# A linear-attention block: the opening part split into pieces over two DMA queues, and a new order of work in the first chunks

## The diff under test

The first keys' product needs only the middle third of the projection weight. That third now comes in four pieces on ScalarE's DMA queue, while the first input chunk comes in four pieces on SyncE's; ScalarE makes the high parts and VectorE the low parts, piece by piece, and TensorE waits for each piece (first_keys), with the four quarters of the first keys in four PSUM banks. The value, query, output and linear-layer weights are loaded and split later (WV, WQ, WX, WF, WE in the orders). The first chunk has an order of its own, ORDER_0, and ORDER_K and ORDER_FIRST are rewritten. Chunks 0 and 2 stack their keys in the tile that queries use later, chunks 1 and 3 in the keys' own. The unneeded last reload of the input is gone. The core of the diff:

```diff
+ORDER_0 = """
+WV KP0. KP1. KP2. KP3. KP0 KP1 KP2 KP3 VP0. VP0 XS VP1. KN VP1 VP2. VP2 VP3. KF0 VP3 KF1
+"""
+
+ORDER_K = """
+KP0. KF2' KV0' KP0 KF3' KV1' WQ0 WX0 KP1. KF4' KV2' KP1 KF5' KV3' WF0 KP2. KF6' KV4' KP2 KF7' KV5' WQ1 WX1 KP3.
+KF8' KV6' KP3 KF9' KV7' WF1 VP0. KF10' KV8' VP0 KF11' KV9' KN XS VP1. KF12' KV10' VP1 KF13' KV11' WQ2 WX2 VP2. KF14'
+KV12' VP2 KF15' KV13' WF2 WQ3 WX3 VP3. KF0 KV14' VP3 KF1 KV15' WF3
+"""
+
 ORDER_FIRST = """
-KP0. KF4' KP0 KV3' KF5' KP1. KV4' KF6' KP1 KV5' KF7' KP2. KV6' KF8' KP2 KV7' KF9' KP3. KV8' KF10'
-KP3 KV9' KF11' QP0. KV10' KF12' QP0 KV11' KF13' KN KV12' KF14' KV13' KF15' KV14' QP1. KV15' QP1 VP0. VP0
-VP1. VP1 WM QP2. QP2 VP2. VP2 XS QP3. QP3 KF0 VP3. KF1 KV0 VP3 KF2 KV1 KF3 KV2 KV3 KF4 KF5 KV4 KF6 KV5
-"""
-
-ORDER_K = """
-KP0. KF4' KP0 KV3' KF5' KP1. KV4' KF6' KP1 KV5' KF7' KP2. KV6' KF8' KV7' KF9' KP2 KV8' KF10' KP3. KV9' KF11'
-KV10' KF12' KP3 KV11' KF13' KV12' KF14' VP0. KV13' KF15' KV14' KN VP0 KV15' VP1. VP1 VP2. VP2 XS KF0
-VP3. KF1 KV0 VP3 KF2 KV1 KF3 KV2
+KP0. KF2' KV0' KP0 KF3' KV1' KP1. KF4' KV2' KP1 KF5' KV3' KP2. KF6' KV4' KP2 KF7' KV5' KP3. KF8' KV6' KP3 KF9' KV7'
+WM QP0. KF10' KV8' QP0 KF11' KV9' KN QP1. KF12' KV10' QP1 KF13' KV11' WE0 VP0. KF14' KV12' VP0 KF15' KV13' WE1 VP1.
+KV14' VP1 KV15' WE2 QP2. QP2 KF0 WE3 VP2. KF1 VP2 KF2 KV0 QP3. KF3 KV1 QP3 KF4 KV2 XS VP3. KF5 KV3 VP3 KF6 KV4 KV5
 """
 
...
+            if kind == "KP" and (b, c) == (0, 0):
+                return (bank_a, bank_y, bank_qf, bank_nm)[i]
...
-            return stack["k"] if s == "q" and n > LAST_Q and n % 2 else stack[s]
+            if s == "k":
+                return stack["q"] if n in (0, 2) else stack["k"]
+            return stack["k"] if n > LAST_Q and n % 2 else stack["q"]
...
-            return 3 if b < 0 or b == 0 and c < CPB - 1 else 0 if b == 0 else 1
+            if b == 0:
+                return 5 if c == 0 else 0 if c == CPB - 1 else 3
+            return 1
...
+            def rows_of_w(w, part):
+
+                return w[:, D * part:D * (part + 1)].rearrange("(k p) n -> p k n", p=P)
...
             for kb in range(KB):
-                sp.dma_start(w_place[kb], wqkv[kb * P:(kb + 1) * P, :]).then_inc(w_loaded[kb], 16)
-                if kb == 1:
-                    load_xt(0)
+                sp.dma_start(xt_f[:, kb, :], xt[0, :, kb, :]).then_inc(xk_loaded[kb], 16)
+            sp.dma_start(bias_qk[:, :], bqk).then_inc(qk_loaded, 16)
             for r in range(3):
-                sp.dma_start(omega_f[DH * r:DH * (r + 1), :], omega).then_inc(S["const_loaded"], 16)
-            sp.dma_start(bias_qk[:, :], bqk).then_inc(S["const_loaded"], 16)
-            sp.dma_start(bias_v16[:, :], bv.partition_broadcast(P)).then_inc(S["const_loaded"], 16)
-            sp.dma_start(bias_out[:, :], bout.partition_broadcast(P)).then_inc(S["const_loaded"], 16)
-            for r in range(2):
-                sp.dma_start(attn[64 * r:64 * (r + 1), :], disha).then_inc(S["const_loaded"], 16)
-            for n, w in ((KB, wout), (KB + 1, wffn)):
-                sp.wait_ge(S["w_ready"], n - KB + 1)
-                sp.dma_start(w_place[n].rearrange("p (k n) -> p k n", k=KB),
-                             w.rearrange("(k p) n -> p k n", p=P)).then_inc(w_loaded[n], 16)
+                sp.dma_start(omega_f[DH * r:DH * (r + 1), :], omega).then_inc(qk_loaded, 16)
+            sp.dma_start(wv_f[:, :, :], rows_of_w(wqkv, 2)).then_inc(wv_loaded, 16)
...
-                elif stack_of(s, n) is stack[s]:
-                    wait(sp, f"{s}f_done", 16 * n)
+                elif s == "q":
+                    wait(sp, "kf_done", 16 * B * CPB if n > LAST_Q else 16 * (CPB - 1))
+                    wait(sp, "qf_done", 16 * n)
                 else:
-                    wait(sp, "kf_done", 16 * B * CPB)
+                    wait(sp, "kf_done", 16 * (n if n >= CPB else n - 1))
...
+                elif kind == "WL":
+                    if kA == 0:
+                        sp.dma_start(wq_f[:, :, :], rows_of_w(wqkv, 0)).then_inc(wq_loaded, 16)
+                        sp.dma_start(wo_f, rows_of_w(wout, 0)).then_inc(wo_loaded, 16)
+                        sp.wait_ge(S["wk_lo"], KB)
+                        sp.dma_start(wf_f, rows_of_w(wffn, 0)).then_inc(wf_loaded, 16)
+                        for r in range(2):
+                            sp.dma_start(attn[64 * r:64 * (r + 1), :], disha).then_inc(disha_loaded, 16)
+                        sp.dma_start(bias_v16[:, :], bv.partition_broadcast(P)).then_inc(bv_loaded, 16)
+                        sp.dma_start(bias_out[:, :], bout.partition_broadcast(P)).then_inc(bo_loaded, 16)
...
-            pe.wait_ge(S["setup"], 1)
-            pe.wait_ge(S["pool_const"], 2)
...
+            def first_keys(bank, i, what):
+
+                for kb in (range(0, KB // 2) if what == "first" else range(KB // 2, KB)):
+                    for s, m, w_sem, x_sem in (("hi", "hi", "wk_hi", "xk_hi"), ("lo", "hi", "wk_lo", "xk_hi"),
+                                               ("hi", "lo", "wk_lo", "xk_lo")):
+                        if i == 0:
+                            wait(pe, w_sem, kb + 1)
+                            wait(pe, x_sem, kb + 1)
+                        last = nc.tensor.matmul(bank[:, :], w3[s][:, kb, D + P * i:D + P * (i + 1)],
+                                                xt_p[m][:, 0, kb, :], start=kb == 0 and (s, m) == ("hi", "hi"),
+                                                stop=kb == KB - 1 and m == "lo")
+                if what == "last":
+                    last.then_inc(S["kp_done"], 1)
...
+                        if kA == 0 and i == 0:
+                            wait(pe, "wv_lo", 1)
...
+                    if kA == 0:
+                        wait(pe, "setup", 1)
+                        wait(pe, "pool_const", 2)
...
-                        wait(pe, "w_ready", KB + 1)
+                        wait(pe, "wq_lo", KB)
...
+            for kb in range(KB):
+                nc.scalar.dma_start(wk_f[:, kb, :], wqkv[P * kb:P * (kb + 1), D:2 * D]).then_inc(wk_loaded[kb], 16)
+            for kb in range(KB):
+                act.wait_ge(xk_loaded[kb], 16)
+                nc.scalar.activation(xt_hi[:, 0, kb, :], xt_f[:, kb, :], ACT.Copy).then_inc(S["xk_hi"], 1)
+                act.wait_ge(wk_loaded[kb], 16)
+                nc.scalar.activation(wqkv_hi[:, kb, D:2 * D], wk_f[:, kb, :], ACT.Copy,
+                                     scale=WS).then_inc(S["wk_hi"], 1)
...
-                    if i == 0:
-                        wait(act, "kv_done", 16 * kA)
+                    if kA > 0:
+                        wait(act, "kv_done", 16 * (kA - 1) + HPG * (i + 1))
...
-            for n in range(KB):
-                dve.wait_ge(w_loaded[n], 16)
-                split_w(n, wqkv_hi[:, n, :], wqkv_lo[:, n, :])
-                if n == 1:
-                    split_x(0, 0)
-            dve.wait_ge(S["const_loaded"], 16 * 8)
...
+            for kb in range(KB):
+                dve.wait_ge(S["xk_hi"], kb + 1)
+                v.tensor_tensor(xt_lo[:, 0, kb, :], xt_f[:, kb, :], xt_hi[:, 0, kb, :],
+                                ALU.subtract).then_inc(S["xk_lo"], 1)
+                dve.wait_ge(S["wk_hi"], kb + 1)
+                v.scalar_tensor_tensor(out=wqkv_lo[:, kb, D:2 * D], in0=wk_f[:, kb, :], scalar=WS,
+                                       in1=wqkv_hi[:, kb, D:2 * D], op0=ALU.mult,
+                                       op1=ALU.subtract).then_inc(S["wk_lo"], 1)
...
-            v.memset(den[:, :, :], 1.0).then_inc(S["setup"], 1)
-            for n, hi, lo in ((KB, wout_hi, wout_lo), (KB + 1, wffn_hi, wffn_lo)):
-                dve.wait_ge(w_loaded[n], 16)
-                if n == KB:
-                    split_w(n, *(w[:, :, :].rearrange("p k n -> p (k n)") for w in (hi, lo)))
...
+                elif kind == "WV":
+                    if kA == 0:
+                        dve.wait_ge(wv_loaded, 16)
+                        split_w("wv", 0, wv_f[:, :, :], wqkv_hi[:, :, 2 * D:3 * D], wqkv_lo[:, :, 2 * D:3 * D])
+                elif kind == "WQ":
+                    if kA == 1:
+                        dve.wait_ge(wq_loaded, 16)
+                        split_w("wq", i, wq_f[:, i, :], wqkv_hi[:, i, 0:D], wqkv_lo[:, i, 0:D])
+                elif kind == "WX":
+                    if kA == 2:
+                        dve.wait_ge(wo_loaded, 16)
+                        split_w("wo", i, wo_f[:, i, :], wout_hi[:, i, :], wout_lo[:, i, :])
...
+                elif kind == "WE":
                     if kA == CPB - 1:
-                        even_w()
+                        if i == 0:
+                            dve.wait_ge(S["w_mean"], 1)
+                        even_w(i)
...
-            split_x_low(0, 0)
...
```

(115 more changed lines are left out.)

17 lines of the change are left out of this document (5 added, 12 removed).

## What the kernel has to compute

```python
def _feature_map(t, omega):
    t_omega = jnp.einsum('bhnd,dm->bhnm', t, omega)
    norm_sq = 0.5 * jnp.sum(t * t, axis=-1, keepdims=True)
    return jnp.exp(t_omega - norm_sq)
...
qkv = x @ Wqkv + bqkv
...
k_sum = jnp.sum(k_prime, axis=2)
denominator = jnp.einsum('bhnm,bhm->bhn', q_prime, k_sum)[..., None]
k_v = jnp.einsum('bhnm,bhnd->bhmd', k_prime, v)
numerator = jnp.einsum('bhnm,bhmd->bhnd', q_prime, k_v)
out = numerator / (denominator + 1e-06)
...
return out @ Wout + bout
...
result = jnp.einsum('bsd,od->bso', x, weight)
pooled = x.reshape(*x.shape[:-1], x.shape[-1] // r, r).sum(axis=-2)
return result + pooled @ disha
...
x = _layernorm(x + _L0_attn_ref(x, ...), axis=-1)
x = _layernorm(x + _L0_ffn_ref(x, ...), axis=-1)
```

## Where the time went without the edit

| what | value |
|---|---|
| median of 3 runs | 2515.36 us (2514.74 to 2518.56) |
| the profiled execution | 2516.29 us |
| its span | 2514.4 us |
| TensorE busy | 2376.0 us, 94% |
| VectorE busy | 1935.5 us, 77% |
| ScalarE busy | 1271.5 us, 51% |
| GpSimd busy | 464.3 us, 18% |
| granted TensorE clock over the run | 0.99 |
| share of TensorE in the chain that ended last | 77% |

### Profiler output for the unedited kernel

How to read it: one execution, slowest core, us unless ns; L and a number is a source line. 1 busy time by engine, 2 the same in 40 slices (tenths; PEclk the granted TensorE clock), 3 DMA queues, 4 the chain that set the end, 5 groups by cost and what they waited for, 6 DMA issues and landing times.

```text
span 2514.4 us, 54598 instructions
## 1 busy us (share of the span) xinstructions
PE 2376.0 (94%) x21000; PEld 1323.5 (53%) x21000; DVE 1935.5 (77%) x3896; ACT 1271.5 (51%) x2305; POOL 464.3 (18%) x522
## 2 busy tenths in 40 slices
PE   5888999999999999999999999999999999997887
PEld 2444555555555555555555555555555555554443
DVE  5556778787778878787787877878877887877786
ACT  2434555555555555555555555555555555554443
POOL 2010212221111222121222111122212122211111
PEclk9999999999999999999999999999999999999998
DMA  5222332332332332233233233323323323322221
GB/s 173 66 63 69 94 93 70 102 94 67 97 90 80 88 103 76 78 94 93 70 102 95 70 93 90 85 83 102 83 72 103 88 68 102 96 70 61 62 80 43
DMA packets 158929, 214.11 MB, mean 85 GB/s; under 512 B 19312, under 2 KB 119760, under 8 KB 154448
## 3 DMA queue, kind: packets, MB, share of 16 engines
q1 hardware_dynamic: 158672, 210.63, 30.0%
HBM read 74.24 MB, written 33.55 MB: 43 GB/s over the span
## 4 chain that ended last, share of the span: by engine, by line
PE 77%; DVE 10%; issue 5%; ACT 4%; SPq 2%; DMA 1%; POOL 1%; DVEq 0%; ACTq 0%; POOLq 0%
PE bank_a L437 23%; PE bank_y L437 20%; PE bank_x L437 13%; PE bank_qf L535 4%; PE bank_kf L481 4%; PE bank_x L572 4%; PE kv_ps L507 2%; DVE k_feat_lo L776 2%; PE bank_nm L555 2%; SPq L356 2%; ACT k_feat L629 1%; PE kv_ps L513 1%; DVE nm_f L816 1%; PE bank_a L450 1%; PE bank_nm L560 1%
## 5 line engine op out<-in xcount | busy, mean ns | idle before, releaser
L629 ACT ACTIVATE k_feat<-bank_kf 128x512 f32<-128x512 f32 x512 | 305.7, 597 | 245.7 <-PE bank_kf L481 245.1
L776 DVE TENSOR_TENSOR k_feat_lo<-k_feat 128x512 bf16<-128x512 f32 x512 | 372.1, 727 | 74.4 <-ACT k_feat L629 70.6
L638 ACT ACTIVATE q_feat<-bank_qf 128x512 f32<-128x512 f32 x512 | 305.1, 596 | 129.7 <-PE bank_qf L535 120.3
L783 DVE TENSOR_TENSOR q_feat_lo<-q_feat 128x512 bf16<-128x512 f32 x512 | 347.5, 689 | 27.1 <-ACT q_feat L638 24.6
L899 POOL TENSOR_TENSOR rstd<-mean_var,minus_half 128x1 f32<-128x1 f32 x128 | 82.4, 643 | 1269.1 <-DVE mean_var L854 1269.1
L880 POOL TENSOR_TENSOR xt_lo<-xt_f,xt_hi 128x512 f16<-128x512 f32 x132 | 167.0, 1294 | 448.4 <-DVE xt_hi L680 431.3
L886 POOL TENSOR_TENSOR rows<-rows,bias_out 128x512 f32<-128x512 f32 x128 | 173.9, 1360 | 315.7 <-DMA rows<-x 307.8
L481 PE MATMUL bank_kf<-omega_s,stack_k 98*128 98x128 f16 x2048 | 200.7, 220 | 19.1 <-DMA stack_k<-half_norm 10.4
L481 PEld LDWEIGHTS bank_kf<-omega_s,stack_k 98*128 98x128 f16 x2048 | 146.1, 98 | 113.2 <-issue 26.3
L507 PE MATMUL kv_ps<-v_both,k_feat 128*128 128x65 f16 (+1 forms) x2048 | 182.2, 190 | 11.8 <-DVE k_feat_lo L776 10.5
L654 ACT ACTIVATE at_hi<-bank_x 128x512 f16<-128x512 f32 x112 | 66.9, 597 | 248.5 <-PE bank_x L572 248.4
(11 more groups left out here) (163 smaller groups left out, 5202.9 us busy)
## 6 DMA issues: line engine op xcount, KB each, us to landing
xt_f<-xt SPq DMA_DIRECT2D x33, 1024.0 KB, 5.0
stack_k<-t_hi_k SPq DMA_DIRECT2D x256, 128.0 KB, 2.4
rows<-x SPq DMA_DIRECT2D x128, 256.0 KB, 2.9
out<-rows SPq DMA_DIRECT2D x128, 256.0 KB, 2.0
stack_q<-t_hi_q SPq DMA_DIRECT2D x240, 128.0 KB, 2.4
stack_k<-t_lo_k SPq DMA_DIRECT2D x128, 128.0 KB, 2.4
stack_q<-t_lo_q SPq DMA_DIRECT2D x120, 128.0 KB, 2.4
stack_k<-t_hi_q SPq DMA_DIRECT2D x16, 128.0 KB, 3.1
```

The lines of the kernel that those rows point to most:

```text
L629: nc.scalar.activation(k_feat[:, i % 2, :], bank_kf[:, :], ACT.Exp, scale=1.0 / WS).then_inc(S["k_exp"], 1)
L638: nc.scalar.activation(q_feat[:, 2 * pair:2 * pair + 2, :], bank_qf[:, :].rearrange("p (e n) -> p e n", e=2), ACT.Exp, scale=1.0 / WS).the ...
L776: v.tensor_tensor(k_feat_lo[:, u, :], k_feat[:, u, :], k_feat_hi[:, u, :], ALU.subtract).then_inc(S["kfl"], 1)
L783: v.tensor_tensor(q_feat_lo[:, at, :], q_feat[:, at, :], q_feat_hi[:, at, :], ALU.subtract).then_inc(S["qfl"], 1)
```

## Measured

Faster: a run takes 1.5% less time than it did.

The changed kernel takes 2476.74 us (median of 4 runs, 2471.96 to 2480.24) against 2516.96 us (4 runs) before. The ratio is 0.9845 with a 95% interval of 0.9827 to 0.9863, so 40 us, or 1.6%, are gone.

A forecast was written before the change was run, and what follows sets the result against it. TensorE was taken to set the pace after the opening, the first 200 of 2514 us. Gains of 15 us at the start and 14 in the chunks sum to 29, giving 2486 us, 8 times in 10 between 2475 and 2499.

The forecast's parts named there:

- The start: Opening: first matmul at about 7 us instead of 20.40, first stack moves at 23 to 24 against 38.06, 15 us gained.
- the slow phase: First key matmuls: some 20 of 48 at 0.43 us, the rest at 0.22, about 15 us, keys done at 22.
- The reason given for the late start: Opening before: TensorE stood still for 20.40 us, waiting for VectorE to split all three thirds of the weight.
- The chunks: Keys-only chunks fall from 38.5 and 40.0 to 33 to 35 us; 14 us in all, including 4 elsewhere.
- the waits that I had named: TensorE's idle time in chunks: stack's last transfer, 10.4 us in three waits; low feature parts, 7.5 us in twelve.
- Alternating stacks start the moves earlier, and features spread over the whole chunk stop the second kind: Chunks: stack waits (10.4 us) shrink, waits for low feature parts (the second kind, 7.5 us) stop; the clock sags less.
- I take none of it as lost: Weight splits moved into the chunks load VectorE, busy for only 18.6 of 38.5 us; no loss counted.
- The stall that I had named as the strongest way to a slower kernel: First chunks: VectorE's split waits and the shared stack stall each by over 10 us, giving 2521 us; slower, chance 0.02.
- The fourth chunk: Fourth chunk and the end of the first: 4 us gained together.
- What the opening gains should reach the end whole: After the first 200 of 2514 us, TensorE sets the pace in unchanged order, so the opening's gain persists fully.

## Looking back

### Why the prediction was right in its direction and too small

I forecast 2486 us, 29 us less; measured were 2476.7 us, 40 us less. The time lies in the range (2475 to 2499 us) by 1.7 us only: two terms were too small and one statement about the end was too simple.

**The main cause of the outcome.** TensorE has work almost all the time in the first 175 us: it starts at 6.5 us and not at 20.4, and the second and third chunk's first stack moves are followed by the next after 31.4 and 31.7 us where it had been 40.0 and 39.9 (306 and 304 matmuls against 311 and 319). At the fifth chunk's first stack move the kernel is 43.4 us ahead: 18.2 us from the opening, 15.5 us of idle time in the chunks behind it, and 9.8 us in which the same 1284 matmuls took less time at a granted clock of 0.99 instead of 0.93.

**The start, forecast at 15 us, was 18.2 us.** The first matmul came as forecast (6.52 us, forecast 7). The mis-sized part was the slow phase: I took 20 matmuls at 0.43 us, but from the eighth matmul on, at 10.05 us, they started 0.22 us apart. Thirteen fewer at 0.21 us more each are 2.7 us, and the keys were done at 19.1 us where I had said 22. Before, 16 matmuls had run ahead of the first fast one at 29.82 us, with a wait of 2.5 us for GpSimd among them; I had carried that count over, and a little more. That the gain is TensorE's earlier start is shown by holding it until 16.0 us: the kernel took 2486.3 us, and all of the 9.1 us lost at the first move were still lost at the fifth. No run had the new order and both stacks behind the old opening, so what these two are worth without the early start is not shown.

The reason given for the late start, that TensorE waited for VectorE to split all three thirds of the weight, was not the whole of it. The kernel before:

```profile
15.12 1.76 DVE L686 SCALAR_TENSOR_TENSOR wqkv_lo<-squares_q,wqkv_hi 128x1536 f16<-128x1536 f32 x1
18.41 0.22 DVE L695 CAST omega_s<-omega_f 96x128 f16<-96x128 f32 x1 [1.53 <-DMA attn<-disha]
```

The last split was done at 16.9 us. VectorE then waited 1.5 us for the last of the constants and prepared them, so 3.5 us of the 20.4 belong to the constants. The new opening takes both out of TensorE's way.

**The chunks, forecast at 14 us, were 25.3 us.** This is the step that failed in size. I named the waits and said that the clock should sag less, but I had put no price on the clock and expected 33 to 35 us a chunk. The clock alone was 9.8 us. Of the idle time, 15.5 us, the waits that I had named gave 7.4 us (stack) and 4.5 us (low features); TensorE's waits for ScalarE's features, which I had not named, gave another 5.8 us (8.2 to 2.4), and a new wait for GpSimd took 2.9 us back. That waits cost clock as well is shown by the kernel before with 16 matmuls that nobody reads ahead of each of its first three stack waits: more work, the clock at 1.00 where it had been at 0.54, and 5.7 us less time. Its three waits account for some 6 of the 9.8 us (6.0 us less between the first and the fifth move); that the other 4 us went with the other waits that fell is argued, and no run took them apart. The Trainium skill, page "TensorE: Matmul & The Clock Gate", section "What's actually happening", says that the throttled clock is the default and that activity releases it. The trace agrees: 0.77 and then 0.54 around and behind an idle 3.9 us, and 1.00 when the same 3.9 us were filled.

**"Alternating stacks start the moves earlier, and features spread over the whole chunk stop the second kind" was right only for the two together.** With the new opening in place the fifth chunk's first move came at 207.2 us with neither, at 208.6 us with two stacks in the old order, at 200.0 us with the new order and one stack, and at 174.9 us with both. Two stacks alone win nothing, the order alone 7 us, both 32 us. The times, 7, 6, 17 and 40 us below the kernel before, say much the same: nothing, 10 and 33 us. Part of the order's 7 us is the place of the weight splits, since the old order gained 3.9 us from that alone. With the old order the waits for features (22.4 us) take over from the stack's; with the new order the last feature of a chunk is read late, and with one stack the move has to wait for it, and TensorE for the move (25.9 us in four waits).

**"I take none of it as lost" for the moved weight splits: the new order shows no large loss, the old one does.** In the changed kernel no wait of TensorE for a low feature is longer than 1.5 us in the first 200 us. In the old order, with the last four splits set between its pieces, one such wait was 6.0 us and the kernel lost 4.8 us of its lead in that chunk; with the same splits in one block the fifth move came 3.9 us sooner. The stall that I had named as the strongest way to a slower kernel, VectorE waiting for weights loaded behind the first stack, did not show: it had its first piece of the query weight split at 39.8 us with no wait.

**The fourth chunk, forecast to win as well, did win, though its moves hide it.** From the fourth to the fifth move it took 62.5 us after and 61.1 before, but the new order had put off 95 matmuls into this stretch (467 against 372). With them TensorE's idle time was still 8.7 us against 9.9, at a clock of 0.97 against 0.92. At 0.11 us for a matmul on average (140.35 us over 1284) the 95 are some 10 us, so that the same work was done some 9 us sooner; this is an estimate. More was there: TensorE waits 2.9 us for GpSimd's low part of the next input, and the clock is at 0.68 in the window from 155 to 160 us.

**"What the opening gains should reach the end whole" held within a few us.** Of the lead of 43.4 us in the profiled execution 42.3 were left at the 32nd chunk and 38.3 at the end; the medians give 40. The last part is the same code but for the dropped reload of the input. The kernel with only the new opening, the old order and the last splits in one block lost some too: its trace is 15.0 us ahead at the fifth chunk and 12.0 at the end, and its median is 8 us less. Below is how much the last part varies by itself.

### What to carry to other kernels

When the engine that sets the pace has to wait, price the gap twice: the idle time itself, and the matmuls behind it that run at the lower clock; here three gaps of 2.7 to 3.9 us cost about 2 us of clock each on top. A second buffer and a new order can each be worth little (nothing and 7 us at the fifth chunk) and 32 us together, because one moves the release of the buffer and the other decides whether anybody needs it; test them as a pair. And when setup work is moved off the opening into an in-order engine, put its pieces away from the operations that others wait for and from a long pass of an engine beside which they run slower; the runs here moved them away from both at once, so which of the two counts more is not shown.

### What the runs showed of the hardware that I had not expected

**The end of the run differs by 7 us with the same matmuls.** From the 32nd chunk's first move to the end, all eight traces of this study hold the same 1983 matmuls (the kernels with the old opening also redo the input's split for a reload that nobody needs); windows of four of them, in the order after, before, with one stack, with the new opening alone:

```profile
2178.33:2476.10 297.77, 247.40 (x1983) 0.94 0.23 65
```

```profile
2220.64:2514.40 293.76, 241.73 (x1983) 0.96 0.23 66
```

```profile
2202.87:2493.70 290.83, 239.79 (x1983) 0.97 0.23 67
```

```profile
2212.66:2503.20 290.54, 241.16 (x1983) 0.96 0.23 67
```

The stretch took from 290.5 to 297.8 us, mostly longer where the granted clock was lower. Four of the 5.1 us that the changed kernel's lead lost are in this stretch, so they need not come from the change. Why the clock sags more in one execution than in another stays open.

**Beside GpSimd only some of VectorE's operations are slower.** The timeline of the kernel after, while GpSimd made the low part of an input chunk:

```profile
56.75 5.96 POOL L942 TENSOR_TENSOR xt_lo<-xt_f,xt_hi 128x512 f16<-128x512 f32 x4 [29.81 <-DVE xt_hi L726]
57.52 0.69 DVE L808 TENSOR_TENSOR v_both<-bank_y,v_both 128x512 f16<-128x512 f32 x1 [0.25 <-ACT v_both L668]
58.12 0.71 DVE L814 TENSOR_TENSOR k_feat_lo<-k_feat 128x512 bf16<-128x512 f32 x1
58.76 1.38 DVE L730 TENSOR_SCALAR wqkv_hi<-rows 128x512 f16<-128x512 f32 x1
60.17 1.53 DVE L732 SCALAR_TENSOR_TENSOR wqkv_lo<-rows,wqkv_hi 128x512 f16<-128x512 f32 x1
61.62 1.64 DVE L814 TENSOR_TENSOR k_feat_lo<-k_feat 128x512 bf16<-128x512 f32 x1
63.18 0.68 DVE L808 TENSOR_TENSOR v_both<-bank_a,v_both 128x512 f16<-128x512 f32 x1
63.78 0.68 DVE L814 TENSOR_TENSOR k_feat_lo<-k_feat 128x512 bf16<-128x512 f32 x1
64.38 0.41 DVE L730 TENSOR_SCALAR wqkv_hi<-rows 128x512 f16<-128x512 f32 x1
```

The three operations from 58.76 us on, with all their inputs in SBUF, took 1.38, 1.53 and 1.64 us; the first and the third kind took 0.41 and 0.68 us once GpSimd was done. The one with an input in PSUM kept its 0.69 us beside GpSimd. One with two SBUF inputs, at 58.12 us, got through in 0.71 us, so not every one is held. The Trainium skill, page "SBUF — State Buffer", section "Who interferes with whom", says that the two engines take turns at a shared pair of ports, and names two SBUF inputs or a two-port mode as what makes a VectorE operation need it. The slow rows agree; the row at 58.12 us, with two SBUF inputs and no delay, does not show it.

**The granted clock of the records is not the whole story in the opening.** The windows say 1.00 for the first 20 us after, yet its first matmuls started 0.43 us apart, as did those from 20.4 us on before. There the distance between starts shows the half rate and the record of the clock does not. The kernel before with its waits filled has the same opening, and its record says 0.50 from 28 to 30 us, while its first matmuls too stand in a window at 1.00; so in the opening read the starts.
